# A vision tower's selective scan: preparation and recurrence in one block, by image halves

## The chip, the cores and the metric

One core of one Trainium2 chip runs the whole program. The metric is device time in microseconds (us) of one execution, as a median over runs. Engines are named as in the profile: PE is TensorE (PEld its weight loads), DVE is VectorE, ACT is ScalarE, POOL is GpSimd, SP is SyncE, which here issues nearly all DMAs.

## The reference, cut to what matters

The program takes 16 images, makes 36 patch tokens and a class token of each (T = 37, width 192), and runs two layers. The part that changes is the first layer's selective scan:

```python
xz = x @ W_in
xp, z = jnp.split(xz, 2, axis=-1)               # 384 channels each
Bm, Cm = jnp.split(xp @ W_x, 2, axis=-1)        # 64 states
dt = jax.nn.softplus(xp @ W_dt + b_dt)
A = -jnp.exp(A_log)
# for each token t:  h = exp(dt_t * A) * h + dt_t * x_t * B_t ;  y_t = sum over states of h * C_t
y = _selective_scan(xp, dt, A, Bm, Cm) + xp * D
y = y * jax.nn.silu(z)
return y @ W_out
```

## The kernel before, in words

`build_scan_block` holds the layer norm, the scan and the output projection. All 592 tokens (16 images of 37) lie along the free axis; the 384 channels are KI = 4 groups of P = 96 partitions. It has two blocks, and the end of the first is a barrier for all engines.

**First block, preparation, all images at once.** PE makes the layer norm's sums, then the projections: x (L474), dt (L480), B and C (L481, L482) and z (L484), each in two halves of 296 tokens; a float32 matmul of the code is two instructions in the trace. ScalarE and VectorE turn the dt projection v into softplus, group by group: DVE takes -|v| (L538), ACT Exp (L496), then Ln (L499), DVE and POOL a correction term (L541, L448), DVE the sum (L547), dt (L549) and dt*x (L551). SP stores dt*x to DRAM as `x_rows` (L425; four DMAs, each 96 partitions x 16 images = 1536 runs of 37 float32, 148 bytes). dt is split into three bf16 parts (ACT L507 and L511, POOL L451, DVE L560) so that a matmul can spread it exactly. ACT takes SiLU of z last (L520).

**Second block, recurrence.** A step n handles COLS = 888 columns, that is 24 channels of each of two channel halves (128 partitions = 2 halves x 64 states) for 37 tokens; 8 steps (c = 0 to 7) make an image, 128 steps the loop. For a step: SP has loaded the dt rows of the image (`bc_rows` to `rows_bc`, L613; the store before it, L607, is 96 partitions x 12 rows = 1152 runs of 37 bf16, 74 bytes) and dt*x, repeated over 64 partitions (L600; 128 DMAs in all, each writing 444 KB, four pairs per image, one pair for two steps). PE spreads dt into one of three PSUM buffers (`spread`, L648), ACT makes exp(dt*A) in place (L725), POOL multiplies dt*x by B in place (L748), DVE runs the recurrence (L771) into `hs`. A step later or more, PE sums over states (`sums`, L662, four bursts at c = 1 to 4 of the next image), ACT copies (L717), PE transposes (L672), DVE adds (L762), POOL gates (L739).

Each engine runs its program in the written order and waits on semaphores. `spread(n)` waits until scan n-3 has freed its buffer. `xs` has one buffer of eight steps, so the load of pair j for image b waits for scan 2j+1 of image b-1. SP's queue is in order: a wait there holds every later DMA.

## Time and profile before

| | us |
|---|---|
| median of 3 runs (lowest to highest) | 835.47 (830.27 to 840.33) |
| the profiled execution: its time | 832.1 |
| the profiled execution: its span | 830.1 |

The span lies inside the profiled execution's own time, which is 2.0 us longer. In a timeline row the first two numbers are start and length in us from the span's start, and `[1.78 <-DMA ...]` is how long the engine had been idle and what ended it.

### The profile page before, as it was taken

To read this page: it belongs to the slowest core of one execution; us is meant where nothing else is said; L and a number is where in the kernel's file an instruction comes from. 1 tells how busy PE (TensorE), PEld (TensorE's weight loads), DVE (VectorE), ACT (ScalarE), POOL (GpSimd) and SP (SyncE) were. 2 spreads that over 40 slices of the span, in tenths; PEclk is the share of its full clock that TensorE was granted. 3 is DMA by queue.
4 is the path that set the end of the run, shared out by engine and by line. 5 is a ranking of instruction groups with operands and counts; after the bars stand their busy time and mean duration, and the time that the engine had idled before them with its cause. 6 is when DMAs were issued, how large, how long until landed. Compare 5 with 4: busy or idle time off the path is not lost. (4 is left out here: it accounts for less than half of the span.)

```text
span 830.1 us, 12025 instructions
## 1 busy us (share of the span) xinstructions
PE 601.8 (72%) x4691; PEld 420.3 (51%) x4691; DVE 497.9 (60%) x610; ACT 333.4 (40%) x474; POOL 424.1 (51%) x313
## 2 busy tenths in 40 slices
PE   1869912556665556675772789999997887769997
PEld 1535600212222122221342779999974665459996
DVE  5043746789899988999826686434212564274542
ACT  0430443444545445454324524453302334355440
POOL 0020416688999989989725535555405011036441
PEclk9968965565557555556695899999985998759998
DMA  4040179999999999999434013220002000032200
GB/s 118 1 88 3 20 63 180 200 220 224 225 232 223 224 228 229 227 227 229 108 101 137 1 34 102 79 84 0 1 1 28 1 2 2 9 113 65 70 15 22
DMA packets 60468, 85.77 MB, mean 103 GB/s; under 512 B 35448, under 2 KB 49316, under 8 KB 60420
## 3 DMA queue, kind: packets, MB, share of 16 engines
q1 hardware_dynamic: 59344, 84.43, 46.5%
q10 hardware_dynamic: 1076, 0.68, 0.3%
q8 instruction: 33, 0.54, 0.3%
q14 instruction: 15, 0.12, 0.1%
HBM read 82.36 MB, written 2.73 MB: 103 GB/s over the span
## 5 line engine op out<-in xcount | busy, mean ns | idle before, releaser
L771 DVE TENSOR_TENSOR_SCAN hs<-PS,xs 128x888 f32<-128x888 f32 x128 | 248.9, 1993 | 48.3 <-POOL xs L748 29.1
L748 POOL TENSOR_TENSOR xs<-xs,bb 128x888 f32<-128x888 f32 x128 | 242.2, 1921 | 51.4 <-DMA xs<-x_rows 51.3
L725 ACT ACTIVATE PS<-PS,a_neg 128x864 f32<-128x864 f32 x128 | 122.1, 956 | 145.4 <-PE PS L648 145.2
L1243 POOL TENSOR_TENSOR moe_hid_lo<-moe_hid,moe_hid_hi 128x592 fp32r<-128x592 f32 x72 | 109.8, 1550 | 112.1 <-ACT moe_hid_hi L1415 111.2
L648 PE MATMUL PS<-rows_bc,sel 12*128 12x512 bf16 (+1 forms) x256 | 70.6, 506 | 130.1 <-DVE hs L771 98.4
L648 PEld LDWEIGHTS PS<-rows_bc,sel 12*128 12x128 bf16 x256 | 13.3, 98 | 190.9 <-DVE hs L771 132.0
L1288 PE MATMUL PS<-moe_x_hi,moe_w_hi 128*128 128x296 f32 x288 | 89.0, 319 | 21.6 <-DVE moe_x_lo L1456 15.9
L662 PE MATMUL PS<-hs,c_diag 128*32 128x192 f32 x1184 | 102.5, 482 | 0.0
L1305 PE MATMUL PS<-moe_w_hi,moe_hid_hi 128*128 128x192 f32 (+1 forms) x360 | 97.3, 270 | 0.9 <-DVE moe_gT L1530 0.9
L1421 ACT ACTIVATE moe_hid<-PS,VB 128x592 f32<-128x592 f32 x72 | 54.4, 756 | 108.1 <-PE PS L1288 99.2
L1305 PE MATMUL PS<-moe_w_lo,moe_hid_hi 128*128 128x192 f32 (+1 forms) x360 | 97.3, 270 | 0.0
L1305 PE MATMUL PS<-moe_w_hi,moe_hid_lo 128*128 128x192 f32 (+1 forms) x360 | 97.0, 270 | 0.0
L1544 DVE SCALAR_TENSOR_TENSOR moe_acc<-PS,moe_gate,moe_acc 128x192 f32<-128x192 f32 (+1 forms) x70 | 26.5, 413 | 99.7 <-PE PS L1305 99.5
L1288 PE MATMUL PS<-moe_x_lo,moe_w_hi 128*128 128x296 f32 x288 | 86.2, 311 | 0.0
L662 PEld LDWEIGHTS PS<-hs,c_diag 128*32 128x32 f32 x1184 | 47.1, 152 | 44.6 <-issue 23.9
L1288 PEld LDWEIGHTS PS<-moe_x_hi,moe_w_hi 128*128 128x128 f32 x288 | 57.5, 200 | 23.6 <-issue 20.2
L1305 PEld LDWEIGHTS PS<-moe_w_hi,moe_hid_hi 128*128 128x128 f32 (+1 forms) x360 | 66.0, 183 | 1.3 <-DVE moe_gT L1530 1.2
L1305 PEld LDWEIGHTS PS<-moe_w_hi,moe_hid_lo 128*128 128x128 f32 (+1 forms) x360 | 66.0, 183 | 0.0
L1305 PEld LDWEIGHTS PS<-moe_w_lo,moe_hid_hi 128*128 128x128 f32 (+1 forms) x360 | 65.9, 183 | 0.0
L1288 PEld LDWEIGHTS PS<-moe_x_lo,moe_w_hi 128*128 128x128 f32 x288 | 57.4, 199 | 0.0
L1415 ACT CAST moe_hid_hi<-moe_hid 128x592 fp32r<-128x592 f32 x72 | 47.3, 679 | 0.0
L1288 PE MATMUL PS<-moe_x_hi,moe_w_lo 128*128 128x296 f32 x144 | 44.8, 311 | 0.0
(240 smaller groups left out, 808.1 us busy)
## 6 DMA issues: line engine op xcount, KB each, us to landing
xs<-x_rows SPq DMA_DIRECT2D x128, 444.0 KB, 9.9
moe_w<-in_L_ffn_w SPq DMA_DIRECT2D x8, 576.0 KB, 5.1
moe_w<-in_L_ffn_w SPq DMA_DIRECT2D x8, 384.0 KB, 3.4
moe_w<-in_L_ffn_w SPq DMA_DIRECT2D x16, 192.0 KB, 3.9
rows_bc<-bc_rows SPq DMA_DIRECT2D x32, 83.2 KB
moe_w<-in_L_ffn_W SPq DMA_DIRECT2D x8, 288.0 KB, 3.1
img<-in_x SPq DMA_DIRECT2D x3, 576.0 KB, 6.6
moe_w<-in_L_ffn_W SPq DMA_DIRECT2D x8, 192.0 KB, 2.5
```

The costliest lines, as they stand in the source:

```text
L648: mm = pe.matmul(decay_ps(n)[:, x0:x1], sel[r, c // (STEPS // 2), :], rows[r, b % 2, at + x0:at + x1], start=True, stop=True)
L662: mm = pe.matmul(bank(6 + b % 2)[32 * q:32 * q + 32, 0:DI // 2], c_diag[:, b % 2, at:at + 32], hs[:, b % 2, :, t, :], start=(i == 0), stop ...
L725: act.activation(d, d, ACT.Exp, scale=a_neg[:, 0:1]).then_inc(s_da, 1)
L748: pool.tensor_tensor(x, x, bb[:, b % 2, :].unsqueeze(1).to_broadcast([128, GRP, T]), ALU.mult).then_inc(s_u, 1)
L771: dve.tensor_tensor_scan(hs[:, b % 2, :, :, c].rearrange("p f t -> p (f t)"), decay_ps(n), xs[:, c, :], 0.0, ALU.mult, ALU.add).then_inc(s ...
L1243: pool.tensor_tensor(hid_p[s][1][:, m, :], hid[(s * MC + m) % 3][:, :], hid_p[s][0][:, m, :].bitcast(F32), ALU.subtract).then_inc(s_hlo, 1)
L1288: mm = pe.matmul(bank(2 * ((s * MC + m) % 2) + p)[:, 0:b - a], w, x, start=(n == 0), stop=(n == 4))
L1305: mm = pe.matmul(bank(4 + j)[0:c, (i % 2) * D:(i % 2 + 1) * D], hid_p[s][hi][:, m, i * 128:i * 128 + c], w2_p[s][wi][:, m, :], start=(n == ...
L1415: act.copy(hid_p[s][0][:, m, :], hid[(s * MC + m) % 3][:, :]).then_inc(s_hhi, 1)
L1421: act.activation(hid[(s * MC + m) % 3][:, :].rearrange("p (i f) -> p i f", i=2), pair(2 * ((s * MC + m) % 2)), gelu, bias=VB[:, bass.ds(ro ...
L1544: a = dve.scalar_tensor_tensor(acc[0:c, i, :], o, gs, acc[0:c, i, :], ALU.mult, ALU.add)
```

## The change

The two blocks become one. The images are taken in two halves of 8 (HT = 296 tokens). The first half is prepared ahead of the loop, group by group. The second half's projections, softplus and splitting are placed inside the loop at fixed steps: PE's projections at steps 4 to 36 in one spare PSUM bank (`job`), ACT's parts at steps 5 to 46, DVE's at steps 28 to 49. The chain for dt is rewritten: ACT takes Abs, Exp and 1+e, DVE the correction, ACT the Ln; the D*x product moves from DVE to ACT, and a dummy Ln stands ahead of the first Exp. `x_rows` is stored image by image (16 DMAs of 384 runs of 148 bytes), the dt rows for two images at once (8 stores of 1152 runs of 148 bytes, 8 pairs of loads). The step's PSUM columns are cut at an image-channel boundary (13 and 11 channels of 37) instead of at column 512; one PSUM bank instead of two holds the sums over states, and `c_diag` and `y_tok` have one buffer. The layer norm's `xc` and `sq` serve as `v` and `e`/`dt`. The arithmetic of softplus's correction is reordered, the result is the same function.

The core of the diff:

```diff
-    bc_d = nc.dram_tensor("bc_rows", [B, ROWS, P, T], BF16).ap()
...
+    bc_d = nc.dram_tensor("bc_rows", [B // 2, ROWS, P, 2, T], BF16).ap()
...
+        w_in = sb("w_in", [P, K, 2 * DI])
+        w_b = sb("w_b", [P, KI, 2, NS])
...
+                def store_x(b):
+                    p = b // HB
+                    sp.wait_ge(s_dtc, dt_chain(DTX, KI + p))
+                    sp.dma_start(x_d[b].rearrange("m p t -> p m t"),
+                                 dtx[:, :, (b % HB) * T:(b % HB + 1) * T]).then_inc(s_xw[b % 2], 16)
+
+                def store_rows(r):
+                    at = 2 * r % HB * T
+                    sp.wait_ge(s_lo, KI + 2 * r // HB)
+                    sp.dma_start(bc_d[r].rearrange("r p i t -> p r (i t)"),
+                                 parts[:, :, :, at:at + 2 * T].rearrange("p i k t -> p (i k) t")
+                                 ).then_inc(s_wr[r % 2], 16)
+
...
+                        sp.wait_ge(s_xw[b % 2], 16 * (b // 2 + 1))
+                    if j == 0 and b in (2, 4):
+                        for i in range(2):
+                            sp.wait_ge(s_xw[i], 16 * b)
...
+                store_x(0)
+                store_rows(0)
                 load_x(0, 0)
...
+                load_rows(0)
+                for j in range(1, STEPS // 2):
+                    load_x(0, j)
+                store_x(1)
+                store_rows(1)
+                for b in range(1, B):
+                    if b % 2 == 0:
+                        load_rows(b // 2)
+                    if HB - 1 <= b < B - 1:
+                        store_x(b + 1)
+                    if HB <= b < B - 2 and b % 2 == 0:
+                        store_rows(b // 2 + 1)
+                    for j in range(STEPS // 2):
+                        if b == HB - 1 and j == 2:
+                            store_rows(HB // 2)
+                        sp.wait_ge(s_sc, STEPS * (b - 1) + 2 * j + 2)
+                        load_x(b, j)
+                        if b == 1 and j == 1:
+                            store_x(2)
+                            store_x(3)
+                            store_rows(2)
+                        if b == 2 and j == 1:
+                            for i in range(4, HB):
+                                store_x(i)
+                            store_rows(3)
...
+                    pr = b // 2
+                    if c == 0 and b % 2 == 0:
+                        pe.wait_ge(s_rd[pr % 2], 32 * (pr // 2 + 1))
...
+                for m in range(KI):
+                    project_x(0, m)
+                pe.wait_ge(s_xp, KI)
+                for m in range(KI):
+                    project_dt(0, m, range(KI))
+                project_bc(0, 0, range(KI))
+                project_bc(0, 1, range(KI))
+                for m in range(KI):
+                    project_z(0, m)
+                pe.wait_ge(s_bc, 2)
                 spread(0)
+                pe.wait_ge(s_silu, 1)
...
+                    if n in (4, 6, 8, 10):
+                        project_x(1, (n - 4) // 2)
+                    if 12 <= n < 24 and n % 3 < 2:
+                        if n == 12:
+                            pe.wait_ge(s_xp, 2 * KI)
+                        project_dt(1, (n - 12) // 3, range(2 * (n % 3), 2 * (n % 3) + 2))
+                    if n == 24:
+                        pe.wait_ge(s_v, 2 * KI)
+                    if 24 <= n < 30 and n % 3 < 2:
+                        project_bc(1, (n - 24) // 3, range(2 * (n % 3), 2 * (n % 3) + 2))
+                    if n == 30:
+                        pe.wait_ge(s_bc, 4)
+                    if n in (30, 32, 34, 36):
+                        project_z(1, (n - 30) // 2)
...
+                layer_norm_act(act, L, xc, sq, eps, TOK)
+                act.activation(g["norm"]["first"][:, :], ones[:, 0:1], ACT.Ln)
+                act.wait_ge(s_al, 32)
+                act.activation(a_neg[:, :], a_neg[:, :], ACT.Exp).then_inc(s_ae, 1)
...
+                    done = p + at.stop
+                    act.activation(e[:, at, :], v[:, at, :], ACT.Abs).then_inc(s_soft, 1)
+                    act.wait_ge(s_soft, soft(ABS, done))
+                    act.activation(e[:, at, :], e[:, at, :], ACT.Exp, scale=-1.0).then_inc(s_soft, 1)
...
+                    act.activation(l[:, at, :], e[:, at, :], ACT.Identity, bias=1.0).then_inc(s_soft, 1)
+
+                def softplus_ln(p, at):
+                    act.wait_ge(s_cor, p + at.stop)
+                    act.activation(l[:, at, :], l[:, at, :], ACT.Ln).then_inc(s_ln, 1)
...
+                for m in range(KI):
+                    softplus_in(0, one[m])
+                    if m:
+                        softplus_ln(0, one[m - 1])
+                softplus_ln(0, one[KI - 1])
...
-                    if c == 2:
+                    if c == 6:
                         copy_c(b)
-                        if b + 1 < B:
-                            copy_b(b + 1)
+                    if c == 4 and b + 1 < B:
+                        copy_b(b + 1)
+                    if n in (5, 7, 9, 11):
+                        m = (n - 5) // 2
+                        act.wait_ge(s_pj, projected(1, PX, m))
+                        act.wait_ge(s_dtc, dt_chain(DTX, KI))
+                        act.copy(xp[:, m, :], job[0:P]).then_inc(s_xp, 1)
+                    if n in (6, 8, 10, 12):
+                        begin_y(1, (n - 6) // 2)
+                    if n in (14, 17, 20, 23):
+                        m = (n - 14) // 3
+                        act.wait_ge(s_pj, projected(1, PDT, m))
+                        act.wait_ge(s_lo, KI)
+                        act.activation(v[:, m, :], job[0:P], ACT.Identity,
+                                       bias=V[:, ROW_BDT + m:ROW_BDT + m + 1]).then_inc(s_v, 1)
+                    if n == 25:
+                        softplus_in(1, every)
+                    if n in (26, 29):
+                        copy_bc(1, (n - 26) // 3)
+                    if n in (31, 33, 35, 37):
+                        m = (n - 31) // 2
+                        act.wait_ge(s_pj, projected(1, PZ, m))
+                        act.copy(silu[:, m, HT:TOK], job[0:P]).then_inc(s_z, 1)
+                    if n == 32:
+                        softplus_ln(1, every)
+                    if n == 41:
+                        part_hi(1, every)
+                    if n == 43:
+                        act.wait_ge(s_z, KI)
+                        act.activation(silu[:, :, HT:TOK], silu[:, :, HT:TOK], ACT.Silu).then_inc(s_silu, 1)
+                    if n == 46:
+                        part_mid(1, every)
...
+                for m in range(KI):
+                    pool.wait_ge(s_hi, m + 1)
+                    pool.tensor_tensor(v[:, m, :], dt[:, m, :], parts[:, 0, m, :], ALU.subtract).then_inc(s_r1, 1)
...
+                def correct(p, at):
+                    dve.wait_ge(s_soft, soft(ONE, p + at.stop))
+                    dve.scalar_tensor_tensor(e[:, at, :], l[:, at, :], -1.0, e[:, at, :], ALU.add, ALU.subtract).then_inc(s_cor, 1)
...
+                for m in range(KI + 2):
+                    if m < KI:
+                        dve.wait_ge(s_pj, projected(0, PDT, m))
+                        dve.tensor_scalar(v[:, m, :], bank(4 + m)[0:P, 0:HT], V[:, ROW_BDT + m:ROW_BDT + m + 1], None,
+                                          ALU.add).then_inc(s_v, 1)
+                    if 1 <= m <= KI:
+                        correct(0, one[m - 1])
+                    if m >= 2:
+                        log_sum(0, one[m - 2])
+                        dt_from(0, one[m - 2])
+                        times_x(0, one[m - 2])
+                        zero_first(0, one[m - 2])
...
+                    if n == 28:
+                        correct(1, every)
+                    if n == 34:
+                        log_sum(1, every)
+                    if n == 35:
+                        dt_from(1, every)
+                    if n == 36:
+                        times_x(1, every)
+                    if n == 37:
+                        zero_first(1, every)
+                    if n == 43:
+                        dve.wait_ge(s_hi, KI + 1)
+                        dve.tensor_tensor(v, dt, parts[:, 0, :, :], ALU.subtract).then_inc(s_r1, 1)
+                    if n == 49:
+                        part_lo(1, every)
```

## Rows read from the trace of the kernel before

**Rows 1.** The page's head.
```profile
span 830.1 us, 12025 instructions
```
**Rows 2.** Groups of instructions in the loop, 132:413; columns as in the page's costliest groups.
```profile
L771 DVE TENSOR_TENSOR_SCAN hs<-PS,xs 128x888 f32<-128x888 f32 x128 | 248.9, 1993 | 48.3 <-POOL xs L748 29.1 <-ACT PS L725 18.9
L748 POOL TENSOR_TENSOR xs<-xs,bb 128x888 f32<-128x888 f32 x127 | 240.4, 1921 | 34.9 <-DMA xs<-x_rows 34.8
L725 ACT ACTIVATE PS<-PS,a_neg 128x864 f32<-128x864 f32 x128 | 122.1, 956 | 145.4 <-PE PS L648 145.2
```
**Rows 3.** Windows, core 0: stretch, PE, PEld, DVE, ACT, POOL busy, PEclk, DMA share, GB/s.
```profile
98.70:115.00 16.30, 8.34 (x34) 5.17 (x32) 14.00 (x19) 8.31 (x13) 7.35 (x4) 0.83 0.92 56
227.00:244.00 17.00, 10.48 (x96) 3.81 (x92) 15.77 (x11) 8.64 (x12) 15.58 (x10) 0.60 1.04 233
382.00:398.00 16.00, 9.30 (x88) 3.38 (x84) 15.37 (x11) 8.22 (x13) 15.21 (x10) 0.71 1.00 232
```
**Rows 4.** Timeline of preparation and loop start: start, length, engine, line, operation [idle before].
```profile
63.22 10.82 PE L474 MATMUL PS<-xn,w_in 96*96 96x296 f32 x32 [1.78 <-DMA w_c<-in_L_attn_W_x]
68.27 5.28 PEld L474 LDWEIGHTS PS<-xn,w_in 96*96 96x96 f32 x21 [0.21 <-issue]
74.91 16.19 PE L466 MATMUL PS<-xp,w_dt 96*96 96x296 f32 x64 [0.86 <-DVE xp L527]
...
80.84 0.70 ACT L496 ACTIVATE e<-e 96x592 f32<-96x592 f32 x1 [16.98 <-DVE e L538]
...
93.52 1.28 ACT L499 ACT_TABLE_LOAD   x1
94.81 2.46 ACT L499 ACTIVATE l<-e 96x592 f32<-96x592 f32 x4
...
118.40 0.31 SPq L607 DMA_DIRECT2D bc_rows<-parts  x1
118.43 0.22 ACT L706 COPY bb<-Bs 128x37 f32<-128x37 f32 x1 [2.31 <-PEq L411]
...
122.32 0.82 SPq L613 DMA_DIRECT2D rows_bc<-bc_rows  x2
...
132.16 3.90 DVE L771 TENSOR_TENSOR_SCAN hs<-PS,xs 128x888 f32<-128x888 f32 x2 [18.86 <-ACT PS L725]
```
**Rows 5.** Timeline at 99 to 105 us, VectorE and GpSimd side by side.
```profile
99.66 0.77 DVE L549 SCALAR_TENSOR_TENSOR dt<-v,l 96x592 f32<-96x592 f32 x1
...
102.37 1.83 POOL L451 TENSOR_TENSOR v<-dt,parts 96x592 f32<-96x592 f32 x1
103.07 1.76 DVE L549 SCALAR_TENSOR_TENSOR dt<-v,l 96x592 f32<-96x592 f32 x1
```
**Rows 6.** Timeline of VectorE in the loop: first scans of images 3, 7, 14; two runs of scans.
```profile
191.12 2.01 DVE L771 TENSOR_TENSOR_SCAN hs<-PS,xs 128x888 f32<-128x888 f32 x1 [1.44 <-POOL xs L748]
...
211.22 11.52 DVE L771 TENSOR_TENSOR_SCAN hs<-PS,xs 128x888 f32<-128x888 f32 x6 [0.28 <-POOL xs L748]
...
259.66 2.01 DVE L771 TENSOR_TENSOR_SCAN hs<-PS,xs 128x888 f32<-128x888 f32 x1 [0.52 <-POOL xs L748]
...
381.18 2.01 DVE L771 TENSOR_TENSOR_SCAN hs<-PS,xs 128x888 f32<-128x888 f32 x1 [0.64 <-POOL xs L748]
...
411.49 1.99 DVE L771 TENSOR_TENSOR_SCAN hs<-PS,xs 128x888 f32<-128x888 f32 x1
```
**Rows 7.** DMA issues: line, count, KB each, median us to landing.
```profile
bc_rows<-parts SPq DMA_DIRECT2D x16, 83.2 KB, 11.1
...
x_rows<-l SPq DMA_DIRECT2D x4, 222.0 KB, 8.8
```
**Rows 8.** Timeline of TensorE in image 4 of the loop.
```profile
211.53 2.15 PE L662 MATMUL PS<-hs,c_diag 128*32 128x192 f32 x24
213.61 0.60 PE L648 MATMUL PS<-rows_bc,sel 12*128 12x512 bf16 x2
...
215.47 0.39 PE L648 MATMUL PS<-rows_bc,sel 12*128 12x512 bf16 x2
```

More of the change, by code:

```diff
@@ L637, in _, with project_x @@
             @block.tensor
             def _(pe):
+                layer_norm_pe(pe, L, h, sq, over[:, :], TOK)
+                def project_x(p, m):
+                    a, b = HALVES[p]
+                    from_one(pe, s_xp, KI * p + m if p else 0)
+                    for k in range(K):
+                        mm = pe.matmul(first_bank(p, m)[0:P], w_in[:, k, m * P:(m + 1) * P], xn[:, k, a:b],
+                                       start=(k == 0), stop=(k == K - 1))
+                    mm.then_inc(s_pj, 1)
@@ L765, in _ @@
+                for m in range(KI):
+                    part_lo(0, one[m])
+                dve.wait_ge(s_cz, 3)
                 for n in range(ALL):
```

432 lines of the change are left out of this document (203 added, 229 removed).

## The prediction

> **What bounds the kernel now.** I read the profiled execution: 830.1 us of span [rows 1], 2.0 us more around it, 832.1 us in all, 3.4 below the median of the runs (835.47). The change touches one stretch: from the scan's projections at 63.22 to the end of the last scan, 411.49 + 1.99 = 413.5 [rows 4, 6]. What follows is the same code, and I move it as a whole.
>
> The timeline splits this stretch at the first scan, 132.16 [rows 4]. Ahead of it lie 68.9 us in which no scan runs. From it on lie 281.3 us for 128 scans. The grouped view of that loop shows what ends last there: DVE scans for 248.9 us and waits 29.1 for POOL; POOL multiplies for 240.4 and waits 34.8 for the loads of x; ACT is half idle [rows 2]. The windows say the same: DMA share 1.04 beside 15.8 of 17 us of DVE with a store of dt rows, 1.00 beside 15.4 of 16 without one [rows 3]. So in the loop DMA, DVE and POOL are all nearly full. Whatever the change puts there is hardly hidden on those three; ACT and PE have room.
>
> The size of the small stores there: images 7 to 13 (from 259.66 to 381.18) take 17.4 us each, images 14 and 15, behind which no dt rows are stored, 16.15 [rows 6]. Of that difference I take 1.0 us for one store of 1152 runs.
>
> **The preparation, step by step.** Start 63.22 as before (last weight). *x projection:* 16 of the 32 instructions. The last 21 weight loads fit 5.28 us, 0.25 each; the 11 ahead of them took 5.05 us, 0.46 each [rows 4]. Half: 11 at the first rate and 5 at the second, about 6.5, so 69.8, and with the last copy 70.4 (was 74.91). *dt projection:* half of 16.19 is 8.1, 2.0 per channel group: values v at 73.0, 75.0, 77.0, 79.0. *ACT:* 0.22 for 37 columns and 0.70 for 592 [rows 4] give 0.44 for 296 and 1.2 for the 1184 of later. Per group Abs, Exp, 1+e, Ln: 1.8 us, under PE's 2.0. But before, ACT needs a table load of 1.28 between Exp and Ln although nothing else lies between the two [rows 4]. The new order is Exp, Exp, Ln, Exp, Ln, Exp, Ln, Ln: five switches, 6.4 us, and ACT becomes the pace. Link by link, the DVE corrections in between: 1+e of group 0 ends at 74.5, of group 1 at 76.5; load and Ln 0 at 78.3; Abs, load, Exp, 1+e of group 2 at 81.0; load and Ln 1 at 82.7; group 3 at 85.4; load and Ln 2 at 87.1; Ln 3 at 87.6. *DVE* then has sum, dt and dt*x of the last group, 3 x 0.46 (half of 0.77 and some start [rows 5]), to 90.1; the bf16 parts by ACT 0.44, POOL 1.0 (half of 1.83 [rows 5]), ACT 0.44, DVE 0.46, two groups in the queue, to 93.0, when the first row store goes out (was 118.40). From that store to the first scan it was 13.8 us [rows 4]; no edit shortens this chain of store, load, PE, ACT, so the first scan stands at 106.8. **Gain 25.**
>
> Bounds: the row store was waited for 3.9 us (118.40 to 122.32 [rows 4]); its runs are now 148 bytes, and a store of x with 1536 such runs took 8.8 us [rows 7], so up to 8.8 x 0.75 - 3.9 = 2.7 later; DVE's and POOL's lock (below) up to 2: gain 20. With no alternate table loads, 5 to 6 more: gain 31. Removed at nothing: the block barrier (in the 118.40), DVE's and POOL's old correction (replaced), D*x (ACT, idle then).
>
> The page "ScalarE: Activation LUTs" of the Trainium skill ("What ACT_TABLE_LOAD costs") adds a drain of about 1.38 us to each load. Here the Ln starts at 94.81, where the load ends (93.52 + 1.28) [rows 4]: the row decides. By the page the preparation would be an estimated 5 x 1.38 = 6.9 longer.
>
> **The loop, by images.** *Images 0 to 2* took 191.12 - 132.16 = 59.0, 7 more than three of the later ones, for row stores and the x loads of image 1 collide. After, one x and one row store (1536 runs) instead of three row stores (3456) stand ahead of image 1's loads: 1.7 us less at 1.0 per 1152. Six more x stores follow. I take **-2**, bounds -5 and +5.
>
> *Images 3 to 6* (191.12 to 259.66, 68.5 us): all row and x stores for them are out, so the loads set at most 16.15 each. Here come six DVE instructions of 1184 columns with two SBUF inputs: steps 28, 34, 35, 36, 43, 49. Each is at most 2 x 0.77 = 1.5 us. But the same instruction took 1.76 instead of 0.77 when it began at 103.07, with POOL at work since 102.37 [rows 5]: it waits until POOL is through. In the loop POOL is in a multiply of 1.92 nearly always, and six scans in a row take 11.52 [rows 6], so POOL has just begun one when a scan ends: the wait is up to 1.9. While DVE stands in one, POOL waits, then the next scan. A step so costs 1.5 to 3.4; I take 2.6, times six 15.6. 4 x 16.15 + 15.6 = 80.2: **+11.5**. Bounds: no wait 64.6 + 9 = 73.6, +5; full wait 64.6 + 20.4 = 85, +16.5.
>
> *Images 7 to 13:* one x store each and four row stores. 384 runs of x: 6144 runs kept 16 engines 0.92 x 16.3 = 15.0 us busy [rows 3], 0.94 per 384; at the rate of the 74-byte runs in the loop, 0.33. Row stores: 1.0 by count, 2.8 at the x stores' rate. The nearest rows are the same tensor for x and the same pattern in the same queue for the rows: 7 x 0.94 + 4 x 1.0 = 10.6 against 7 x 1.0 to 1.25 before: **+2.5**; bounds -2.5 (x at 0.33) and +11 (both dear). *Images 14, 15:* nothing.
>
> *PE and ACT in images 0 to 4:* 80 projection instructions in 20 jobs stand in PE's queue ahead of a later spread, and behind a late spread wait ACT's exp and DVE's scan. At the rate of the first eleven instructions a job of four is 1.8 us, at that of the later ones 1.0 [rows 4]. A spread may be late by two scans less its own 0.60 and ACT's 0.95, 2.2 us, since three buffers run ahead [rows 2, 8]. ACT's largest additions are Abs+Exp+1+e at 25 (3.6), Ln at 32 and SiLU at 43 (1.2 + two loads = 3.8 each), against 1.0 us free per step (1.92 - 0.95 [rows 2]) and those 2.2 of lead: about 0.6 each at worst, in images where DVE stands anyway. I take **+3** for both; bounds 0 and 20 (rival 3).
>
> DVE's waits on ACT (steps 28, 34, 43, 49) find ACT's step done two or more steps earlier; only scans are queued behind them. SP's new waits (x landed, image 2; the split rows at image 7, step 49's work, asked for after scan 51) hold later loads only if a store takes over an image: at nothing, or inside the bounds of images 0 to 2.
>
> **Sum.** -25 - 2 + 11.5 + 2.5 + 3 = -10. 832.1 - 10 = **822 us**, 825 if the runs lie above the profile as before.
>
> **Rivals.** (1) *One table set serves Ln and Exp.* The dummy Ln ahead of Exp would then load it once, and five loads go from the preparation, some from the loop. Against: Exp's load before did not serve the Ln behind it [rows 4]; for: the order is now the other way round. 822 - 5.5 = 816. The skill's page named above ("Table sets: the hidden batching unit") lists a set with both; whether this program gets it no row shows. (2) *The second half is hidden after all.* DVE's six steps get the port at once, since POOL runs out of loads (34.8 us of waits [rows 2]), x runs cost 0.33, PE is early: -25 - 2 + 5 - 2.5 + 0 = -24.5, **808 us**. For it speaks that DVE idled 29.1 us; against, that most of that idleness stood at stores that are now elsewhere. (3) *PE becomes the bound, slower.* At the lower level of its clock (1.2 GHz, granted 0.5) an image needs on PE 8 x 0.60 and 74 sums at 2.15 for 24, 11.4 us [rows 8], with the transposes about 12; images 1 to 3 get five jobs each, 9.2: 21.2 against 16.2, +5 three times and about 2 in image 4: +17. It decides if the granted clock in these images stays under 0.5 x 21.2 / 16.2 = 0.65. Then -25 - 2 + 11.5 + 2.5 + 17 = +4, with the dearer runs (+8.5) +12.5: **836 to 845 us**. Against: in a stretch in which PE works from 211.53 on, its spread falls from 0.60 to 0.39 by 215.47 [rows 8], the higher level (2.4 GHz); the loop's mean of 0.60 comes with PE busy for 10.5 of 17 us [rows 3], and the jobs raise that share. (4) *The loop eats it all:* every DVE step pays 3.4 and runs of 148 bytes stay dear: -20 + 5 + 16.5 + 11 + 3 = +15.5 as an end, part of (3)'s side.
>
> **How the numbers follow.** Forecast (815 to 829) 0.50; rival 1, 0.10; rival 2 (800 to 814), 0.24; rivals 3 and 4 (832 to 848), 0.16. The range takes in rival 2 and the lower part of 3 and 4: 802 to 838. A difference of 1% is what this kernel's runs can tell from none. Faster by over 1% means under 823.8 beside 832.1: rivals 1 and 2 and a little over half of the forecast, 0.62. Within 1%: 0.28. Slower: 0.10.
>
> **What would show it.** First scan near 107 us and five table loads between 70 and 88 (without them near 101: rival 1). In the loop DVE's instructions of 96 x 1184 at 1.5 (rival 2) or 2.5 to 3.4. Images 3 to 6 near 80 us together, the others as before. Granted clock in images 1 to 4 above 0.65 and no scan waiting on ACT for long; under it, rival 3. Packets of `bc_rows` and `x_rows`: DMA share near 1.0 with fewer GB/s where they run. The prediction is wrong if the start of the loop is held by a landing that I don't count, or if DVE's steps find POOL idle.

## The result, and the profile after

Slower. The changed kernel takes 857.71 us (median; 851.32 to 861.31), the kernel before in the same comparison 836.13 (830.27 to 840.33): ratio 1.030 (1.025 to 1.035). The forecast was 822, with a range of 802 to 838. Ratios here and below leave disturbed executions out. The profiled execution took 851.32, the lowest of the four.

The page's head, which answers to [rows 1]:

```profile
span 849.5 us, 12104 instructions
```

The span is 19.4 us longer. Where this arises, one reads from the starts of the scans in VectorE's timeline: the time of an image is the distance between the first scans of two images.

| us | before | predicted change | after | change |
|---|---|---|---|---|
| start to first scan | 132.2 | -25 | 107.0 | -25.1 |
| images 0 to 2 | 59.0 | -2 | 67.4 | +8.4 |
| images 3 to 6 | 68.5 | +11.5 | 89.9 | +21.4 |
| images 7 to 13 | 121.5 | +2.5 | 131.3 | +9.8 |
| images 14, 15 | 32.3 | 0 | 31.7 | -0.6 |
| PE and ACT, inside the images | | +3 | | (in the rows above) |
| behind the loop | 416.6 | 0 | 422.1 | +5.5 |

The last row is the same code in both kernels. PE is busy there for 351.3 us before and 358.8 after at a granted clock of 0.88 and 0.87, and the executions below lie between 416.8 and 427.6 (e2, e11), with 422.0 for the kernel before with one edit in its loop (e16); 5.5 is inside that spread. What has to be explained is the loop: +39 where +15 was forecast.

The timeline of PE, ACT, SP and DVE in the preparation after (start, length, engine, line), which answers to [rows 4]; L545 is the x projection, L699 the Ln, L690 the Exp, L484 the first row store, L492 the first row load:

```profile
61.81 6.32 PE L545 MATMUL PS<-xn,w_in 96*96 96x296 f32 x16 [2.13 <-DMA w_c<-in_L_attn_W_x]
...
74.93 1.28 ACT L699 ACT_TABLE_LOAD   x1
76.23 0.45 ACT L699 ACTIVATE l<-l 96x296 f32<-96x296 f32 x1
...
77.03 1.28 ACT L690 ACT_TABLE_LOAD   x1
...
83.62 1.28 ACT L699 ACT_TABLE_LOAD   x1
...
92.11 0.30 SPq L484 DMA_DIRECT2D bc_rows<-parts  x1
...
96.57 0.72 SPq L492 DMA_DIRECT2D rows_bc<-bc_rows  x2
...
107.04 3.91 DVE L904 TENSOR_TENSOR_SCAN hs<-PS,xs 128x888 f32<-128x888 f32 x2 [14.96 <-ACT PS L760]
```

Exp and Ln alternate with a load at every switch, five in all, the last at 83.62, and each Ln starts as its load ends; the first scan stands within 0.3 us of the forecast.

The windows of the loop, images 0 to 2, 3 to 6 and 7 to 13, of before and then of after (columns as in [rows 3]):

```profile
132.20:191.10 58.90, 28.07 (x212) 9.45 (x216) 47.42 (x28) 27.30 (x37) 44.14 (x25) 0.56 1.02 206
191.10:259.70 68.60, 43.84 (x364) 15.53 (x355) 62.99 (x41) 34.69 (x48) 62.20 (x37) 0.57 1.03 226
259.70:381.20 121.50, 76.60 (x649) 27.87 (x652) 110.09 (x71) 61.93 (x84) 108.67 (x64) 0.58 1.03 226
```

```profile
107.00:174.40 67.40, 47.46 (x249) 19.46 (x250) 47.43 (x28) 32.07 (x49) 44.24 (x25) 0.63 1.03 182
174.40:264.30 89.90, 57.55 (x398) 22.34 (x396) 83.85 (x48) 49.67 (x65) 66.07 (x38) 0.59 0.85 175
264.30:395.60 131.30, 74.39 (x670) 28.17 (x670) 109.86 (x71) 61.99 (x85) 107.26 (x63) 0.63 1.03 213
```

There are three different causes. In the first and third stretch DVE is as busy as before; the DMA engines are full in both kernels (1.02, 1.03) but move 182 instead of 206 and 213 instead of 226 GB/s. In the middle the DMA engines have time (0.85) and DVE is busy for 20.9 us more. Its timeline shows on what, with POOL's multiplies beside it:

```profile
195.47 13.23 POOL L834 TENSOR_TENSOR xs<-xs,bb 128x888 f32<-128x888 f32 x7
...
205.09 4.86 DVE L851 TENSOR_TENSOR l<-l,sq 96x1184 f32<-96x1184 f32 x1
...
211.79 1.53 DVE L855 SCALAR_TENSOR_TENSOR sq<-xc,l 96x1184 f32<-96x1184 f32 x1
...
226.80 7.52 POOL L834 TENSOR_TENSOR xs<-xs,bb 128x888 f32<-128x888 f32 x4
...
230.07 5.50 DVE L920 TENSOR_TENSOR xc<-sq,parts 96x1184 f32<-96x1184 f32 x1
...
242.08 16.24 POOL L834 TENSOR_TENSOR xs<-xs,bb 128x888 f32<-128x888 f32 x8
...
247.20 5.58 DVE L867 TENSOR_TENSOR parts<-xc,parts 96x1184 bf16<-96x1184 f32 x1
```

Seven multiplies of POOL follow each other to 208.70, and the DVE step that begins at 205.09 ends at 209.95, 1.25 us after them; a run of POOL ends at 234.32, and the step of 230.07 ends at 235.57, again 1.25 after. These two did not get through between two multiplies; they waited until POOL ran out of input. The step of 247.20 did get through while POOL had more to do (its run goes on to 258.32), but only behind the third multiply. So a step waits for up to three multiplies here. The six steps take 21.8 us, 15.6 were forecast.

The waits of SP's queue and of POOL from 107 on (what waited, for what: us, times, longest), and SP's timeline at its longest wait:

```profile
SPq L498 <- DMA x_rows<-l: 15.8, 1, 15.8
...
POOL xs L834 <- DMA xs<-x_rows: 57.3, 26, 6.2
```

```profile
101.02 0.59 SPq L478 DMA_DIRECT2D x_rows<-l  x1
101.66 0.48 SPq L484 DMA_DIRECT2D bc_rows<-parts  x1
118.02 2.37 SPq L505 DMA_DIRECT2D xs<-x_rows  x4
...
136.33 3.20 SPq L478 DMA_DIRECT2D x_rows<-l  x4
139.58 9.16 SPq L484 DMA_DIRECT2D bc_rows<-parts  x1
```

dt*x of image 1 goes out at 101.02, behind image 0's loads, and SP then stands until it has landed, with image 1's loads queued behind that wait. Not all of the 15.8 us is the landing's: the first of these loads also waits for image 0's second scan, which ends at 110.95, so the landing held it for some 7 us, to 118.02. Two more stores follow at 120, and at 136 the stores of four images go out at once, and the row store behind them needs 9.16 us to be issued. POOL's waits for x in the loop, 34.8 us before [rows 2], are 57.3.

### The profile page after: what moved, and what is told of

It reads as the page before. It is cut to its first block and busy times, and to the rows that moved or that the text cites. A ratio compares the mean times of both kernels' runs of the same rounds, so it can differ in the third digit from the quotient of the medians.

```text
span 849.5 us, 12104 instructions
## 1 busy us (share of the span) xinstructions
PE 617.5 (73%) x4691; PEld 430.2 (51%) x4691; DVE 502.7 (59%) x606; ACT 359.3 (42%) x519; POOL 415.5 (49%) x311
## 5 line engine op out<-in xcount | busy, mean ns | idle before, releaser
L834 POOL TENSOR_TENSOR xs<-xs,bb 128x888 f32<-128x888 f32 x128 | 244.7, 1941 | 68.4 <-DMA xs<-x_rows 68.2
L589 PE MATMUL PS<-rows_bc,sel 12*128 12x481 bf16 (+1 forms) x256 | 66.5, 500 | 131.3 <-DVE hs L904 90.8
L1436 PE MATMUL PS<-moe_x_hi,moe_w_hi 128*128 128x296 f32 x288 | 89.9, 322 | 20.4 <-DVE moe_x_lo L1604 14.7
L1453 PE MATMUL PS<-moe_w_hi,moe_hid_hi 128*128 128x192 f32 (+1 forms) x360 | 101.4, 282 | 0.9 <-DVE moe_gT L1678 0.9
L1453 PE MATMUL PS<-moe_w_lo,moe_hid_hi 128*128 128x192 f32 (+1 forms) x360 | 101.3, 281 | 0.0
L1453 PE MATMUL PS<-moe_w_hi,moe_hid_lo 128*128 128x192 f32 (+1 forms) x360 | 101.1, 281 | 0.0
L1453 PEld LDWEIGHTS PS<-moe_w_hi,moe_hid_hi 128*128 128x128 f32 (+1 forms) x360 | 69.8, 194 | 1.3 <-DVE moe_gT L1678 1.2
L1453 PEld LDWEIGHTS PS<-moe_w_hi,moe_hid_lo 128*128 128x128 f32 (+1 forms) x360 | 70.0, 194 | 0.0
L1453 PEld LDWEIGHTS PS<-moe_w_lo,moe_hid_hi 128*128 128x128 f32 (+1 forms) x360 | 69.9, 194 | 0.0
L1436 PEld LDWEIGHTS PS<-moe_x_hi,moe_w_hi 128*128 128x128 f32 x288 | 58.2, 202 | 22.7 <-issue 19.1
```

The lines of the kernel that those rows point to most:

```text
L589: mm = pe.matmul(decay_ps(n)[:, f0 * T:f1 * T], sel[r, c // (STEPS // 2), :], rows[r, pr % 2, at + f0:at + f1, b % 2, :], start=True, stop ...
L834: pool.tensor_tensor(x, x, bb[:, b % 2, :].unsqueeze(1).to_broadcast([128, GRP, T]), ALU.mult).then_inc(s_u, 1)
L1436: mm = pe.matmul(bank(2 * ((s * MC + m) % 2) + p)[:, 0:b - a], w, x, start=(n == 0), stop=(n == 4))
L1453: mm = pe.matmul(bank(4 + j)[0:c, (i % 2) * D:(i % 2 + 1) * D], hid_p[s][hi][:, m, i * 128:i * 128 + c], w2_p[s][wi][:, m, :], start=(n == ...
```

## The experiments

Each is the changed kernel with the edit named, e16 the kernel before; e5 to e15 have e2's edit as well. The kernel before ran beside every group (medians 834.86 for e1 to e4, 836.03 to e8, 834.33 to e11, 838.76 for e12, 832.42 to e15, 833.15 for e16).

**e1, DVE's six steps on one token of 296** (so dt of the second half is left out but for that token); one of the six, with its helper written out:

```diff
-dve.tensor_tensor(v, dt, parts[:, 0, :, :], ALU.subtract)
+dve.tensor_tensor(v[:, :, 0:1], dt[:, :, 0:1], parts[:, 0, :, 0:1], ALU.subtract)
```

> The six VectorE steps of the second half work on 1 of 296 tokens (so dt of the second half is not the reference's), with all waits kept. After the change they took 21.8 us (2.93, 4.86, 1.53, 1.36, 5.50 and 5.58). Theory A, VectorE and GpSimd lock each other out: images 3 to 6 fall from 89.9 by 18 to 22 us, the kernel by as much, to about 836. Theory B, TensorE's projections are the bound there: the scans wait for TensorE and ACT in place of the steps, and the kernel falls by less than 10. Theory C, the small stores bind: they sit in other images, and images 0 to 2 and 7 to 13 stay at 67.4 and 131.2.

846.15 us (839.26 to 848.45), ratio 1.011 (1.004 to 1.017). Images 3 to 6 fall by 5.9, to 84.0, where theory A had 18 to 22. The steps have next to no work, and still take 14.0 us, because one of them stood until a run of POOL was through, for six multiplies:

```profile
231.47 15.03 POOL L834 TENSOR_TENSOR xs<-xs,bb 128x888 f32<-128x888 f32 x8
...
235.40 11.13 DVE L910 TENSOR_TENSOR parts<-xc,parts 96x4 bf16<-96x4 f32 x1
```

**e2, POOL makes room:** the multiply that comes two behind a DVE step's scan waits for that step.

```diff
+for at, s, count in ((28, s_cor, KI + 1), (34, s_dtc, dt_chain(SUM, KI + 1)), ...):
+    if n == at + 2:
+        pool.wait_ge(s, count)
 pool.tensor_tensor(x, x, bb[:, b % 2, :] ..., ALU.mult)
```

> Same work as after the change; GpSimd's multiply n+2 waits for the VectorE step that follows scan n (six added waits). Theory A: VectorE finds the port free, each step falls to about 1.45 us, 8.7 in all in place of 21.8, GpSimd loses nothing since it is a step ahead: the kernel falls by 10 to 13 us. If the long steps come from anything else than GpSimd's multiplies, they keep their length and the kernel stays, or gets slower by the added waits.

843.30 us (836.21 to 845.89), ratio 1.011 (1.007 to 1.015): faster than after by some 14 us, with a wait added and no work removed. The six steps take 1.36 to 1.48 each, 8.4 in all, images 3 to 6 75.7 instead of 89.9. The other images hardly move: 67.6 beside 67.4 in images 0 to 2, and 134.2 beside 131.3 in images 7 to 13, where executions with the same traffic read 128.5 to 134.2 (e5, e1). The same step as at 205.09 above:

```profile
202.30 1.36 DVE L856 TENSOR_TENSOR l<-l,sq 96x1184 f32<-96x1184 f32 x1
...
203.81 1.93 POOL L839 TENSOR_TENSOR xs<-xs,bb 128x888 f32<-128x888 f32 x1 [1.66 <-DVE l L856]
```

**e3, rows image by image** (74-byte runs, both stores of a pair in one turn of SP).

```diff
-sp.dma_start(bc_d[r].rearrange("r p i t -> p r (i t)"), parts[:, :, :, at:at + 2 * T] ...)
+for b in (2 * r, 2 * r + 1):
+    sp.dma_start(bc_d[b].rearrange("r p t -> p r t"), parts[:, :, :, at:at + T] ...)
```

> The dt rows move image by image again (16 stores of 1152 runs of 74 bytes, loads in pieces of 7104 bytes), all else as after the change. Theory C1, long pieces of 14208 bytes on 12 engines and runs of 148 bytes cost more than they save: images 7 to 13 fall from 131.2 by 4 to 8 us, images 0 to 2 by 2 to 4, kernel 6 to 12 us down. Rival: fewer runs are cheaper, as the count says (1.0 us per 1152): kernel up by about 7 us.

871.50 us (859.63 to 876.64), ratio 1.039 (1.031 to 1.047). Moving two images' rows at once is not what made the kernel slower; that it gains is likely, but the intervals of the two ratios overlap.

**e4, dt*x of two images stored instead of sixteen** (the loads read those two again).

```diff
+if b > 1:
+    return
 sp.dma_start(x_d[b].rearrange("m p t -> p m t"), dtx[...])
```

> Only images 0 and 1 store dt*x, and all images load from these two (the output is not the reference's); 14 stores of 384 runs leave the loop. Theory C2, the x stores in the loop are what the loads wait for: at 1.7 ns per run 14 stores are 9 us, images 0 to 2 fall by 4 to 6 and images 7 to 13 by 4 to 6. Rival, they are hidden or the pair rows are the cost: under 3 us in all.

847.99 us (845.31 to 855.36), ratio 1.018 (1.012 to 1.025). Images 0 to 2 fall from 67.4 to 60.1, images 3 to 6 stay (91.0), and 7 to 13 fall only from 131.3 to 128.8, which is inside the spread of executions with the same traffic: the stores cost most where six of them go out within images 0 and 1. SP's wait for image 1's store is still there (15.6 us).

**e5, one k term in the second half's projections**, 14 matmuls of the code in the loop instead of 40 (the other terms of the second half's sums are left out).

```diff
-for k in range(K):
+for k in range(1 if p else K):
```

> e2_pool_yields once more (ScalarE, GpSimd and VectorE as there), with one change: the second half's projections inside the loop sum over one k term instead of all (14 logical matmuls instead of 40; the second half's numbers are then other ones), and nothing else of the preparation is missing. Theory PE (TensorE at a granted clock of 0.50 to 0.75 with a load of 18.5 of 20.5 us is late in images 3 and 4): images 3 to 6 go from the 75.7 us of e2 to about 70, the loop from 309.5 to about 304, the time from 843 to about 838. Rival DMA (the DMA share of 0.93 to 1.02 in these images sets them, TensorE is covered): images 3 to 6 stay within 1.5 us of 75.7, the time at 842 to 845. Images 0 to 2 (67.6 us) and 7 to 13 (134.2 us) stay in both.

840.97 us (833.94 to 846.97), ratio 1.008 (1.003 to 1.013). Images 3 to 6 take 76.8 beside 75.7 in e2, images 0 to 2 67.5 beside 67.6: in these two executions PE's work is hidden behind the other engines. Image 3 of after, of e2 and of this kernel (windows):

```profile
174.50:196.80 22.30, 22.30 (x112) 9.28 (x111) 18.75 (x13) 12.27 (x18) 18.31 (x11) 0.50 1.02 202
```

```profile
175.70:196.20 20.50, 18.47 (x136) 8.40 (x138) 17.16 (x13) 15.68 (x21) 15.55 (x10) 0.75 1.02 200
```

```profile
176.00:196.50 20.50, 15.13 (x126) 5.99 (x126) 17.35 (x12) 15.74 (x21) 15.55 (x11) 0.67 1.03 199
```

In after PE is busy for all of the image at the lower level of its clock (granted 0.50), as rival 3 has it. In e2 the granted clock of this image was 0.75; there 3.3 us less on PE leaves the image at 20.5, and the DMA share at 1.02 and 1.03. For the lower level e5 settles nothing, but the traces do. VectorE's waits for ACT's exp, which waits for PE's spread, in images 3 to 6 of after, of e2 and of e13 (e2's edit and others, below; image 3 again at 0.50, PE busy throughout):

```profile
DVE hs L904 <- ACT PS L760: 5.8, 4, 2.5
...
DVE hs L909 <- ACT PS L760: 0.5, 2, 0.3
...
DVE hs L915 <- ACT PS L766: 7.6, 6, 2.5
```

Images 3 to 6 take 79.6 and 79.4 in e6 and e13, whose image 3 has the clock at 0.50, and 75.7 in e2 and e9, which have it at 0.75 and 0.67. So the lower level costs about 4 us there; that is read from four executions and not from an edit of the clock. Images 7 to 13 read 128.5 here with no edit that bears on them; executions with the same traffic give 131.3 to 134.2.

**e6, rows stored for two pairs instead of eight** (images 4 to 15 use the rows of those two).

> e2_pool_yields with the row stores of only the first two pairs of images (six of eight stores of 1152 runs of 148 bytes are left out; all row loads stay and read those two pairs again, so images 4 to 15 are computed from other dt rows). Theory store (the stores of short runs take the DMA engines' time: 1152 x about 1.7 ns to 2.4 ns = 2 to 2.8 us of all of them each): images 7, 9 and 11, now 21 to 23 us, fall by 2 to 3 each, images 7 to 13 from 134.2 to 125 to 128, images 0 to 2 by 2 to 4, the time from 843 to 830 to 834. Rival load (the two loads of 12 pieces of 14,208 bytes at the start of each pair hold up the x loads behind them): images 7, 9 and 11 stay over 20.5, the time at 840 to 844.

835.56 us (827.62 to 841.37), ratio 1.000 (0.995 to 1.006). Images 0 to 2 fall by 6.3 to 61.3, images 3 to 6 rise to 79.6 (the clock, see e5) and 7 to 13 stay at 132.0, with 20.5 to 21.6 in images 7, 9 and 11, as the rival had it (its time, 840 to 844, did not come): the gain is in the crowded start, and the alternation of images 7 to 13 (16 and 21 us) does not come from the stores.

**e7, all four Exp ahead of all four Ln** in the first half's preparation.

> e2_pool_yields and in the first half's preparation all four Exp ahead of all four Ln, so that one table load stands where five stood (1.28 us each). Theory tables (the loads stand in the chain before the first scan): first scan from 108.1 to 104, time from 843 to 839. Rival covered (VectorE's chain or the first x loads end last anyway): first scan within 1 us of 108, time 842 to 844. The loop stays 309 to 310 in both.

842.09 us (838.69 to 845.22), ratio 1.006 (1.003 to 1.009). One table load is left of five, and the first scan comes at 107.1 instead of 108.1, not at 104: in this order DVE is late, which now has sum, dt and dt*x of all four groups to do behind the last Exp. (The first scans of all executions of the changed kernel and its edits lie between 105.8 and 108.6, so a difference of 1 us is not clear.)

```profile
79.76 1.28 ACT L699 ACT_TABLE_LOAD   x1
...
87.87 0.89 DVE L863 TENSOR_TENSOR l<-sq,xp 96x296 f32<-96x296 f32 x1
...
90.74 0.46 DVE L871 TENSOR_TENSOR parts<-xc,parts 96x296 bf16<-96x296 f32 x1 [0.18 <-ACT parts L710]
```

**e8, the later row stores in the images without a row load**, on e7.

```diff
-if HB <= b < B - 2 and b % 2 == 0:
-    store_rows(b // 2 + 1)
+if HB < b < B - 1 and b % 2:
+    store_rows((b + 1) // 2)
```

> e7_yields_tables, and the row stores of pairs 5 to 7 go out one image later, in images 8, 10 and 12, which carry no row load. Theory room (images 8, 10 and 12 take 16.1 to 16.5 us, which is VectorE's and GpSimd's own pace of 15.6 to 16, so their DMA has time left, and images 7, 9, 11 take 20 to 23 because load and store meet there): images 7 to 13 go from 134.2 to 127 to 130, the time to 832 to 836, level with the kernel before. Rival sum (the DMA engines are full in both kinds of images, so that what goes out later costs there what it cost here): images 8, 10 and 12 rise by as much as 7, 9 and 11 fall, 7 to 13 stays within 2 us of 134, the time as e7.

841.74 us (833.74 to 847.25), ratio 1.004 (1.000 to 1.008). Images 8 and 10 rise to 18.6 and 17.4, image 7 falls to 21.6, the seven together take 135.2. There was no room: the rival was right.

**e9, dt*x of the first half stored during the preparation**, one DMA behind each group's product, on e2.

```diff
+for m in range(KI):
+    sp.wait_ge(s_dtc, dt_chain(DTX, m + 1))
+    sp.dma_start(x_d[0:HB, m, :, :].rearrange("b p t -> p b t"),
+                 dtx[:, m, :].rearrange("p (b t) -> p b t", t=T)).then_inc(s_xw[0], 16)
-store_x(0)
```

> e2_pool_yields, and dt*x of the first eight images goes out in the preparation, in four DMAs, one behind each VectorE product (at 77.7, 82.0, 86.4 and 89.2 us, where the DMA engines move next to nothing until 89.7), where e2 stores one image at a time and seven of them inside images 0 to 2. Theory burst (e4 took 7.3 us from images 0 to 2 without these stores): images 0 to 2 go from 67.6 to 60 to 61.5, the first scan stays within 1.5 us of 108, the time falls from 843 to 835 to 837, level with the kernel before. Rival queue (the last of the four stores, and what is left of the third, stand ahead of the first row store and x load): the first scan is 3 to 5 us later, the time 839 to 841.

829.74 us (825.01 to 834.24), ratio 0.993 (0.990 to 0.996): faster than both kernels, than the one before by 0.7%. The first scan stands at 107.8, images 0 to 2 take 57.4. That is 10.2 under e2, 2.9 more than e4 gained, which kept SP's wait.

**e10, the row loads in quarters** (pieces of 3,552 bytes instead of 14,208), on e9, and **e11, rows loaded for two pairs instead of eight**, on e2 (images 4 to 15 use the rows of those two).

```diff
+for a in range(0, P, P // 4):          # e10
+    sp.dma_start(rows[32 * g:32 * g + ROWS, r % 2, a:a + P // 4, :, :] ...)
+if r > 1:                              # e11, in load_rows
+    return
```

> e9_early_x_stores, and each load of a pair's rows goes out as four DMAs over a quarter of the row, so in pieces of 3,552 bytes where it were 12 pieces of 14,208 bytes. Theory pieces (12 long pieces hold 12 of 16 DMA engines and delay the x loads behind them, so images 7, 9, 11 and 13 take 20 to 23 us against 16 for their neighbours): these four images fall to 17.5 to 19, images 7 to 13 by 8 to 12, the time to 825 to 829, faster than both kernels. Rival bytes (the DMA engines are full and the bytes cost what they cost): images 7 to 13 within 3 us of e9's, the time within 3 us of e9's.

> e2_pool_yields with the row loads of only the first two pairs (twelve of sixteen loads of 12 pieces are left out; all stores stay, so images 4 to 15 are computed from the rows of the first two pairs). Theory load (e6 left out the stores and images 7, 9, 11 stayed at 20.5 to 21.6): images 7, 9, 11 and 13 fall to 16.5 to 18.5, images 7 to 13 from 134.2 to 119 to 125, image 3 from 20.5 to 18, the time to 826 to 831. Rival store: images 7, 9 and 11 stay over 20, the time at 840 to 844.

e10: 832.16 us (824.70 to 836.82), ratio 0.996 (0.992 to 1.000), images 7 to 13 132.0: the size of the pieces does not matter. e11: 827.07 us (821.83 to 833.34), ratio 0.993 (0.990 to 0.997), and images 7 to 13 fall from 134.2 to 115.8. Images 7 to 13 of e9, whose traffic there is e2's, and of e11:

```profile
240.90:372.80 131.90, 80.78 (x670) 29.39 (x670) 110.57 (x71) 62.37 (x85) 108.80 (x64) 0.58 1.04 214
```

```profile
251.70:367.50 115.80, 72.47 (x646) 27.33 (x646) 109.84 (x72) 61.26 (x84) 108.45 (x63) 0.65 1.03 229
```

The DMA share is the same; without four pairs of row loads the engines move 229 instead of 214 GB/s. (134.2 - 115.8) / 4 = 4.6 us for one pair, 333 KB, of which the bytes alone would take 1.5 at 229 GB/s. With the lowest execution of the same traffic (128.5) in place of 134.2 it is 3.2.

**e12, rows moved in every image's turn, as the kernel before moves them**, on e9.

> e9_early_x_stores with the rows moved as the kernel before moved them: one store of 1152 runs of 74 bytes and two loads of 12 pieces of 7,104 bytes per image, in every image's turn (e3_rows_single had moved both stores of a pair in one turn). Theory pair (the two images' load at once makes images 7, 9, 11 and 13 late by 4 to 6 us, and half of it per image fits beside the x loads, as in the kernel before, where those seven images took 121.5 us with all row traffic in them): images 7 to 13 fall from 131.9 to 122 to 126, the time from 830 to 819 to 825. Rival bytes (a pair's load costs the 4.6 us by which e11 fell, however it is cut): images 7 to 13 stay at 129 to 135, the time at 827 to 833. Rival runs (1152 runs cost nearly the same at 74 as at 148 bytes, so twice as many cost 1 to 2 us more per pair): images 7 to 13 over 135, the time at 834 to 842.

838.30 us (823.75 to 846.95) beside 838.76, ratio 0.989 (0.983 to 0.995); the interval rests on the lowest four of twelve times, and by the medians it is level with the kernel before. Images 7 to 13 take 135.2: the alternation is gone (images 8 to 13 take 17.3 to 19.1 each), but the sum of images 8 to 13 is 110.0 beside 109.6 in e9, and 103.8 in the kernel before, which moves the rows so too. So the pair's size is not what the change lost there. That the second rival of e12, twice as many runs, eats a gain from smaller loads is not excluded: its numbers (over 135, 834 to 842) came out.

**e13, the second copy of the rows on partitions 64 to 75** instead of 32 to 43, on e9; **e14, one copy** on 0 to 11 for both matmuls; **e15, that copy on every tenth partition** (0 to 110, zeros between, so that the matmul runs over 111 partitions).

```diff
-rows[32 * g:32 * g + ROWS, r % 2, :, :, :]
+rows[64 * g:64 * g + ROWS, r % 2, :, :, :]     # e13
+rows[0:ROWS, r % 2, :, :, :]                   # e14
+rows[0:111:10, r % 2, :, :, :]                 # e15
```

> e9_early_x_stores with the second copy of the dt rows on partitions 64 to 75 instead of 32 to 43; bytes, pieces and order of the loads stay. Theory place (few partitions take in a load slowly, and the copies on 0 to 11 and 32 to 43 share what limits them): a pair's loads cost half of the 4.6 us of e11 or less more than their bytes, images 7 to 13 fall from 131.9 to 121 to 125, the time from 830 to 820 to 824. Rivals bytes and count (the loads cost what their bytes or their number cost): images 7 to 13 stay at 130 to 134, the time at 827 to 833. The Trainium skill, page SBUF — State Buffer, section Door 1: The DMA port swizzle, puts partitions 0 to 11 and 32 to 43 on the same three of 16 ports and 64 to 75 on three others, at 27.2 GB/s each: an estimate of 333 KB / 82 GB/s = 4.2 us for a pair before and 2.1 after.

> e9_early_x_stores with one copy of the dt rows on partitions 0 to 11, which both matmuls of a step read; the second load of every pair is left out. Theory place: half the bytes on the same partitions, so half of 4.6 us per pair as in e13, images 7 to 13 at 121 to 125, the time at 820 to 824. Rival bytes: the same half of 4.6 us, 121 to 125 as well. Against both, PE: the two matmuls of a step now follow each other on one group of rows, and if that makes the spread late, images rise by 8 x 0.2 to 0.5 us each and the gain is eaten.

> e14_one_copy with the 12 rows on partitions 0, 10, 20 to 110 (the partitions between hold zeros, so a step's matmul runs over 111 partitions instead of 12). Theory place: the one load now costs little more than its bytes, 166 KB / 229 GB/s = 0.7 us, images 7 to 13 at 116 to 120, the time 4 to 6 under e14, 814 to 819. Rivals bytes and count: as e14, within 2 us. The Trainium skill's section named at e13 would spread these partitions over 9 of 16 ports, at most two rows on one: an estimate of 1.0 us for the load.

| | us, median | ratio to before | images 0 to 6 | images 7 to 13 |
|---|---|---|---|---|
| e9 | 829.74 | 0.993 (0.990 to 0.996) | 133.1 | 131.9 |
| e13 | 817.22 | 0.981 (0.976 to 0.986) | 134.4 | 123.6 |
| e14 | 820.45 | 0.984 (0.979 to 0.988) | 136.0 | 121.1 |
| e15 | 806.31 | 0.968 (0.964 to 0.973) | 124.5 | 119.3 |

e13 moves the same bytes in the same pieces and order, and images 7 to 13 lose 8.3 us: the place of the rows is what cost. The edit also moves PE's second matmul to other rows, but no scan in images 7 to 13 waits for ACT or PE in e9 or e13; what falls is POOL's wait for x, here in images 7 to 13 of e9 and of e13:

```profile
POOL xs L845 <- DMA xs<-x_rows: 23.0, 14, 4.6
...
POOL xs L845 <- DMA xs<-x_rows: 15.2, 7, 4.6
```

Windows of images 7 to 13, e13 and then e14:

```profile
241.10:364.80 123.70, 74.77 (x666) 28.26 (x670) 109.68 (x72) 62.33 (x85) 108.33 (x63) 0.64 1.03 226
```

```profile
242.90:364.10 121.20, 102.78 (x650) 31.53 (x654) 110.59 (x72) 62.21 (x85) 108.30 (x63) 0.50 1.04 225
```

226 and 225 GB/s again, as in the kernel before (226). The Trainium skill's page "SBUF — State Buffer" (section "Door 1: The DMA port swizzle") says that a DMA's rate depends on how many of 16 ports its partitions reach, and puts 0 to 11 and 32 to 43 on the same three; the trace agrees, e11's 4.6 us for a pair beside an estimated 4.2 by that page. In the kernel before, with the same partitions, the price was smaller (e16).

e14 has the gain of half the bytes and pays some on PE: 102.8 us busy instead of 74.8, at a granted clock of 0.50, the lower level. e15 takes 11.5 us less than e14 in images 0 to 6. Its granted clock there is 0.79 (e14 0.59), and in images 7 to 13 0.73, where e9, e13 and e14 have 0.50 to 0.64 with about as many matmuls:

```profile
230.30:349.60 119.30, 80.53 (x650) 26.98 (x652) 109.26 (x72) 61.06 (x84) 108.08 (x63) 0.73 1.04 227
```

VectorE's waits for ACT in images 0 to 6, of e14 and then of e15 (the longest of each lies ahead of the first scan):

```profile
DVE hs L915 <- ACT PS L766: 27.2, 12, 14.2
...
DVE hs L919 <- ACT PS L769: 13.1, 3, 12.5
```

Without the first ones they are 13.0 and 0.6 us, while the waits for POOL are 4.8 and 5.7: what e15 gains over e14 in images 0 to 6 is PE's lateness, not the loads. Against e9 (2.9 for ACT, 10.7 for POOL) the loads are the larger part. e15 changes the place of the load and the width of the matmul at once, and which of the two raised the clock is not shown.

**e16, e13's edit in the kernel before.**

> The kernel before, with e13's edit alone: the second copy of an image's dt rows on partitions 64 to 75 instead of 32 to 43. If the kernel before paid the same price (half of 4.6 us per image, of which the edit takes half), images 7 to 13 fall by 7 x 1.15 = 8, from 121.5 to 112 to 115, the floor of 15.9 per image, and the time by 10 to 16, to 820 to 825. If it did not (one image's load fits into the time that the loads of x left there), images 7 to 13 stay within 2 us of 121.5 and the time within 4 us of the kernel before; then the price came with the change.

828.21 us (823.37 to 832.28), ratio 0.994 (0.991 to 0.998). Images 7 to 13 take 118.0 instead of 121.5. The kernel before paid some of it, 3.5 us, less than half of what the changed kernel paid (8.3). Two rows bear on the preparation: the code up to the first row store is that of the kernel before but for the partitions of one small matrix, and yet the store goes out 4.3 us earlier than in [rows 4], and the first scan stands 5.8 earlier:

```profile
114.10 0.31 SPq L607 DMA_DIRECT2D bc_rows<-parts  x1
...
126.32 7.78 DVE L771 TENSOR_TENSOR_SCAN hs<-PS,xs 128x888 f32<-128x888 f32 x4 [15.29 <-ACT PS L725]
```

## Why the prediction was wrong

In the loop +15 was forecast and +39 came. Of the 24 us between them images 0 to 2 hold 10.4, images 3 to 6 hold 9.9 and images 7 to 13 hold 7.3; the +3 for PE and ACT, which stood beside these rows, and images 14 and 15 take 3.6 off. Three terms failed, each in its own way.

**Preparation: the mechanism right, the size in part by luck.** -25.1 against -25, with the five table loads. Each Ln begins where its load ends, so there was no drain to add. But the projections began 1.4 us earlier than was taken (61.81 for 63.22), the last load 1.8 earlier (83.62 for 85.4) and the first row store 0.9 earlier, while from there to the first scan it took 14.9 instead of 13.8: the errors cancel. The kernel before's side is uncertain too, by the 4 to 6 us of e16's execution. e7 does not price the alternation of the tables, as its order makes DVE late; rival 1's condition did not come, so its price stays untested.

**DVE's steps: the lock right, the wait mis-sized.** The step "the wait is up to 1.9" took one multiply of POOL as the longest wait. A step waited through two or three (4.86, 5.50 and 5.58 us), in e1 through six (11.13). e2 shows it: with POOL made to stop, the same six steps take 8.4 instead of 21.8 us and images 3 to 6 lose 14.2. What is left in e2, 75.7 against 68.5, is 7.2, close to the 8.4 of the steps themselves. Of the 14.2 up to about 4 can be PE's clock, which was higher in e2's image 3 (see e5).

**Images 0 to 2: a wait and six stores put at nothing.** The forecast counted the runs ahead of image 1's loads (-2) and put "SP's new waits ... at nothing", naming image 2's landing and not image 1's; the six x stores that follow had no price. SP stood 15.8 us, some 7 of them for the landing of a store that was queued behind image 0's loads, and six x stores went out within images 0 and 1. e4 took 7.3 us off by leaving these six out, e9 10.2 by putting the x stores where the DMA engines were idle, which all but removes the wait as well (1.0): these images then take 57.4 against 59.0 before, near the -2 that was forecast for the runs. e6 took 6.3 off by leaving out row stores instead, so it is the meeting of the two kinds of stores with the loads that cost, not one kind alone.

**Images 7 to 13: a cost that was not on the list.** +2.5 was taken, +9.8 came, just inside the bound of +11 but not for its reason. The forecast had x and row stores only. e4's seven x stores come to 2.5 in all, inside the spread, and e8 shows no gain from another turn for the row stores. The row loads were not costed, as bytes and queue are the same as before; e11 finds 13 to 18 us there, and e13 gives back 8.3 by the place alone. But the rows lay on the same partitions before, and there the same edit gives 3.5 (e16). e9 is 10.4 longer there than the kernel before (131.9 against 121.5). Of that 4.8 came with the place; with the far copy in both kernels 123.6 stand against 118.0, and the cause of these 5.6 is open. Why the same place costs more in the changed kernel is open too: e12 cut the loads as before and did not regain it.

**PE: rival 3 came in part.** The granted clock in images 1 to 4 was 0.63, just under the 0.65 at which it was to decide, and in image 3 PE was busy throughout:

```profile
127.10:222.50 95.40, 70.38 (x410) 29.30 (x410) 73.85 (x46) 46.49 (x66) 64.86 (x37) 0.63 0.94 176
```

Its price was +17. VectorE's waits for ACT behind PE were 5.8 us in images 3 to 6, and none in images 0 to 2 once the scans had begun, where POOL's waits for x set the pace. That is more than the +3 taken for PE and ACT, and a third of the rival's price.

Together, of +39.0 in the loop: images 3 to 6 give 21.4, where VectorE is busy for 20.9 more, 13.4 of it waiting inside the six steps (21.8 against 8.4 in e2); images 0 to 2 give 8.4, which goes when the x stores and the wait for them leave (e9); images 7 to 13 give 9.8, of which about half goes with the rows' place (e13 against e16) and the rest is open.

## What to carry to other kernels

When work moves into a loop that runs on full DMA queues, a transfer's price is its place: in the queue (list, for each new wait of the issuing engine, what stands behind it, and look for the stretch in which the DMA engines are idle) and on the partitions (here 12 rows on 0 to 11 and again on 32 to 43 held the loop for longer than the same rows on 0 to 11 and 64 to 75). A step that another engine's back-to-back work can lock out needs a gap made for it, and a wait added on that engine can be worth more than removing the step's work. The change itself was good: with these three mended (e15, which also widened a matmul), 3% slower became 3% faster.

## What the runs showed of the hardware that was not expected

- A two-input VectorE step that begins while GpSimd multiplies back to back can wait for several of them: 11.13 us for 4 columns, through six multiplies (e1); 5.50 for 1184 through three, and 1.36 to 1.48 when GpSimd is held (e2). The Trainium skill's page "SBUF — State Buffer" ("Who interferes with whom") lets the later of the two wait until the other has finished; the traces show it waiting for several that began after it.
- Two loads onto 12 partitions each: 4.6 us (3.2 with the lowest execution) for 333 KB in a loop whose loads otherwise run at 229 GB/s, in pieces of 14,208 and 3,552 bytes alike (e10, e11); cheaper by about half with the second copy 64 partitions away instead of 32 (e13).
- The granted clock in images 7 to 13 was 0.50 with a spreading matmul over 12 partitions on one group of rows (e14), 0.73 over 111 partitions (e15). The mean granted clock of the whole execution was 0.74 to 0.76 in all six executions of e14, 0.77 to 0.80 in those of e13 and 0.82 to 0.83 in those of e15.
- A store of 384 runs, issued behind image 0's eight x loads, landed some 17 us after its issue and kept SP standing for 15.8; the median from issue to landing of all sixteen is 12.3:

```profile
x_rows<-l SPq DMA_DIRECT2D x16, 55.5 KB, 12.3
```
